# Layer 0's self and neighbour-input products merged into one with 512 moving columns; second transposition one head later

**Trace summary.** The page is one execution under the profiler, slowest core; times in us unless marked ns, Lnnn a source line. Parts: engine busy times, 40 slices in busy tenths (PEclk is TensorE's granted clock), DMA queues, the critical chain, the costliest instruction groups (busy, mean ns, idle before and its releaser), DMA issues.

```text
span 635.9 us, 21274 instructions
## 1 busy us (share of the span) xinstructions
PE 605.3 (95%) x5510; PEld 552.7 (87%) x5510; DVE 559.5 (88%) x2147; ACT 543.2 (85%) x1604; POOL 458.3 (72%) x1000
## 2 busy tenths in 40 slices
PE   3788999999999999999999999999999999999975
PEld 3677999999999999999999999999999999999764
DVE  4789999999999999999999999999999999998763
ACT  3338989889988889998988999888899989888995
POOL 2238878777787877778787777878777787876673
PEclk9899999999999999999999999999999999999999
DMA  5266565556566655655655565665556556665430
GB/s 182 66 174 160 142 168 163 150 136 169 157 161 161 158 145 135 173 157 160 162 151 151 132 175 158 155 166 149 144 139 174 161 151 171 169 150 127 113 84 35
DMA packets 50852, 94.28 MB, mean 148 GB/s; under 512 B 9217, under 2 KB 9218, under 8 KB 50818
## 3 DMA queue, kind: packets, MB, share of 16 engines
q1 hardware_dynamic: 50818, 93.89, 56.3%
HBM read 26.74 MB, written 8.39 MB: 55 GB/s over the span
## 4 chain that ended last, share of the span: by engine, by line
PE 89%; DVE 4%; issue 3%; ACT 3%; POOL 1%; POOLq 0%; DMA 0%; DVEq 0%; ACTq 0%; SPq 0%
PE ps_front L300 48%; PE ps_t L309 17%; PE ps_s L327 10%; PE ps_ctx L343 9%; PE ps_front L309 4%; ACT probs L470 2%; DVE masked L590 1%; DVE y L577 1%; POOL attn L756 0%; DVE kq L716 0%; DVE l_sum L622 0%; ACT attn_t L480 0%; DVE stats L567 0%; DVE out_sb L612 0%; ACT kq L554 0%
## 5 line engine op out<-in xcount | busy, mean ns | idle before, releaser
L756 POOL TENSOR_SCALAR attn<-probs,inv_sum 128x256 f32<-128x256 f32 x512 | 255.6, 513 | 109.5 <-issue 40.8
L470 ACT ACTIVATE probs<-masked,neg_max 128x256 f32<-128x256 f32 x512 | 256.8, 507 | 51.7 <-POOL neg_max L746 51.3
L590 DVE CUSTOM_DVE_ANT_0 masked<-ps_s,mask 128x256 f32<-128x256 f32 x512 | 193.6, 415 | 25.3 <-PE ps_s L327 17.1
L309 PE MATMUL ps_t<-ident,attn 128*128 128x128 f32 x1024 | 155.8, 274 | 7.1 <-ACT attn_t L480 5.3
L480 ACT ACTIVATE attn_t<-ps_t 128x512 f32<-128x512 f32 x256 | 151.2, 591 | 0.5 <-PE ps_t L309 0.5
L309 PEld LDWEIGHTS ps_t<-ident,attn 128*128 128x128 f32 x1024 | 116.6, 140 | 21.9 <-issue 14.3
L327 PE MATMUL ps_s<-kq_stack 96*128 96x256 f32 x512 | 119.0, 314 | 0.0
L470 ACT ACTIVATION_READ_ACCUMULATOR probs<-masked,neg_max 128x1 f32 x512 | 100.0, 195 | 0.0
L327 PEld LDWEIGHTS ps_s<-kq_stack 96*128 96x128 f32 x512 | 77.7, 190 | 12.9 <-DVE row_max L590 12.4
L300 PE MATMUL ps_front<-w_hi,h1t_hi 128*128 128x256 f32 x256 | 76.2, 298 | 6.2 <-DVE h1t_lo L651 6.2
L300 PE MATMUL ps_front<-w_hi,h1t_lo 128*128 128x256 f32 x256 | 73.0, 285 | 0.0
(11 more groups left out here) (75 smaller groups left out, 1506.1 us busy)
## 6 DMA issues: line engine op xcount, KB each, us to landing
kq_stack<-kq SPq DMA_DIRECT2D x384, 128.0 KB, 2.7
x_sb<-x SPq DMA_DIRECT2D x32, 256.0 KB, 2.8
adjt_sb<-adjt SPq DMA_DIRECT2D x32, 256.0 KB, 4.3
adjq_sb<-adjq SPq DMA_DIRECT2D x32, 256.0 KB, 2.8
mask<-adjq_sb SPq DMA_DIRECT2D x32, 256.0 KB, 2.3
out<-out_sb SPq DMA_DIRECT2D x32, 256.0 KB, 2.8
w_raw<-w SPq DMA_DIRECT2D x1, 512.0 KB, 4.2
w_raw<-wo SPq DMA_DIRECT2D x1, 256.0 KB
```

What stands on the lines that cost most here:

```text
L309: last = nc.tensor.transpose(dst[:, f, t * P:t * P + P], src[:, t, f * P:f * P + P], ident[:, :])
L470: last = nc.scalar.activation(probs[p][:, t, :], masked[p][:, t, :], ACT.Exp, bias=neg_max[:, p, t:t + 1], scale=SCALE2, accum_out=row_sum ...
L590: last = v.tensor_tensor_reduce(out=masked[p][:, t, :], in0=ps_s[p][:, t, :], in1=mask[m][:, t, :], scale=1.0, scalar=LOWEST, op0=ALU.mult ...
L756: last = gp.tensor_scalar(attn[p][:, t, :], probs[p][:, t, :], inv_sum[:, p, t:t + 1], 0.0, ALU.mult, ALU.add)
```

**Starting point.**

- time, median of 3: 638.3 us
- span of the profiled execution: 635.9 us
- PE busy: 605.3 us (95%), 5510 matmuls
- VectorE (DVE) busy: 559.5 us (88%)
- ScalarE (ACT) busy: 543.2 us (85%)
- GpSimd (POOL) busy: 458.3 us (72%)
- DMA: 148 GB/s on average
- chain that ended last: PE 89%, DVE 4%, issue 3%, ACT 3%, POOL 1%
- PE's waits: 9.7 us for y, 6.2 us for h1t_lo, 5.3 us for attn_t, 0.4 us for h2t_lo, others under 2 us each, all in a few places

**Task.**

```python
# x, adj: (32, 256, 256) float32; 8 heads of 32 columns
h = relu(layernorm(x))
deg = adj.sum(-1, keepdims=True)
agg = adj @ h / maximum(deg, 1e-6)
x = x + relu(concat([h, agg], 2) @ W0.T)            # layer 0
h = relu(layernorm(x))
q, k, v = h @ Wq.T + bq, h @ Wk.T + bk, h @ Wv.T + bv   # split into heads
s = (q @ k.T) * 32**-0.5 * (adj + adj)              # per head
x = x + (softmax(s) @ v) @ Wo.T + bo                # layer 1
```

**Change tried.** The two products with W0 become one: for each of its twelve steps one block of h1t is loaded, and 512 columns (256 of the self half of W0, 256 of the neighbour half) pass it. The 512 columns of row block t go to one PSUM bank, so two banks, now one tensor `ps_pair`, are filled together; they are the former `ps_front[1]` and `ps_front[2]`. In PE's list the merged product stands at head 3, where neither product stood, ahead of the context of head 4. The transposition of y2 goes from head 4 to head 5 and into `ps_front[0]`; its high part (ScalarE) goes from head 4 to head 5, its low part (VectorE) from head 5 to head 6. The copy `self_part` on ScalarE goes from head 6 to head 4, behind `nbr_in`'s high part, and `nbr_in`'s low part on VectorE waits for it too. High and low parts become halves of one tensor, which changes only how they are named elsewhere in the diff.

```diff
@@ -133,14 +132,16 @@
         probs = [sb(f"probs{p}", [P, T, N]) for p in range(2)]
         attn = [sb(f"attn{p}", [P, T, N]) for p in range(2)]
         attn_t = sb("attn_t", [P, H, T, N])
-        ctxt = (sb("ctxt_hi", [P, T, N], F32R), sb("ctxt_lo", [P, T, N], F32R))
+        ctxt = sb("ctxt", [P, 2, T, N], F32R)
         out_sb = [sb(f"out_sb{p}", [P, T, F]) for p in range(2)]
 
 
         ps_s = [ps("ps_s0"), ps("ps_s1")]
         ps_t = [ps("ps_t0"), ps("ps_t1")]
         ps_ctx = ps("ps_ctx")
-        ps_front = [ps(f"ps_front{r}") for r in range(3)]
+        ps_front0 = ps("ps_front0")
+        ps_pair = ctx.enter_context(nc.psum_tensor("ps_pair", [P, 2, T, 256], F32))
+        ps_front = [ps_front0, ps_pair[:, 0, :, :], ps_pair[:, 1, :, :]]
 
 
         s_weights_first, s_weights = sem("s_weights_first"), sem("s_weights")
...
@@ -297,8 +298,18 @@
                 for o in range(T):
                     for c in range(T):
                         for n, (a, b) in enumerate(PARTS):
-                            last = mm(dst[:, o, :], stationary[a][:, first_s + c, o * P:o * P + P],
-                                      moving[b][:, first_m + c, :],
+                            last = mm(dst[:, o, :], stationary[:, a, first_s + c, o * P:o * P + P],
+                                      moving[:, b, first_m + c, :],
+                                      start=(c == 0 and n == 0), stop=(c == T - 1 and n == len(PARTS) - 1))
+                return last
+
+            def self_and_nbr_in():
+
+                for t in range(T):
+                    for c in range(T):
+                        for n, (a, b) in enumerate(PARTS):
+                            last = mm(ps_pair[:, t, :, :], h1t[:, a, c, t * P:t * P + P],
+                                      W[:, b, W0 + c:W0 + c + T + 1:T, :],
                                       start=(c == 0 and n == 0), stop=(c == T - 1 and n == len(PARTS) - 1))
                 return last
 
...
@@ -364,7 +375,7 @@
                         m = shifted(i, -2)
 
                         wait_count(pe, s_ctx_lo, m, 1, 1)
-                        bank_read(pe, (s_self_copied, shifted(m, 4)),
+                        bank_read(pe, (s_h2t_lo, shifted(m, 3)),
                                       (s_v_copied, shifted(m, 2)),
                                       (s_added, shifted(m, -1)))
                         product(ps_front[0], ctxt, W, first_m=WO).then_inc(s_out, 1)
...
@@ -381,16 +392,6 @@
 
                         wait_count(pe, s_attn_copied, m, H, H)
                         context(m, 1).then_inc(s_ctx, 1)
-                    if g == 5 and there(i, 3):
-                        m = shifted(i, 3)
-
-                        if at_start(m, 0):
-                            pe.wait_ge(s_w_lo, 1)
-                        wait_count(pe, s_h1t_lo, m, 1, 1)
-                        bank_read(pe, (s_v_copied, shifted(m, -2)),
-                                      (s_added, shifted(m, -5)),
-                                      (s_self_copied, shifted(m, -1)))
-                        product(ps_front[0], h1t, W, first_m=W0).then_inc(s_self, 1)
                     if g == 7 and there(i, 2):
                         m = shifted(i, 2)
 
...
@@ -443,15 +444,16 @@
                         bank_read(pe, (s_l0_sum, shifted(m, -1)),
                                       (s_q_lo, shifted(m, -2)),
                                       (s_nbr_in_lo, shifted(m, -1)))
-                        product(ps_front[1], h1t, W, first_m=W0 + T).then_inc(s_nbr_in, 1)
-                    if g == 4 and there(i, 2):
+                        bank_read(pe, (s_k_lo, shifted(m, -2)))
+                        self_and_nbr_in().then_inc(s_nbr_in, 1)
+                    if g == 5 and there(i, 2):
                         m = shifted(i, 2)
 
                         wait_count(pe, s_y2, m, 1, 1)
-                        bank_read(pe, (s_h1t_lo, shifted(m, 1)),
-                                      (s_k_lo, shifted(m, -1)),
+                        bank_read(pe, (s_v_copied, shifted(m, -1)),
+                                      (s_added, shifted(m, -4)),
                                       (s_h2t_lo, shifted(m, -1)))
-                        transposed(ps_front[2], y2).then_inc(s_y2t, 1)
+                        transposed(ps_front[0], y2).then_inc(s_y2t, 1)
             run(pe, iteration)
 
         @block.scalar
...
@@ -497,13 +499,6 @@
                         wait_count(act, s_ctx, m, 1, -1)
                         nc.scalar.activation(v_sb[m[1] % 2][:, :, :], ps_front[0][:, :, :], copy)\
                           .then_inc(s_v_copied, 1)
-                    if g == 6 and there(i, 3):
-                        m = shifted(i, 3)
-
-                        wait_count(act, s_self, m, 1, 1)
-                        wait_count(act, s_l0_sum, m, 1, 0)
-                        nc.scalar.activation(self_part[:, :, :], ps_front[0][:, :, :], copy)\
-                          .then_inc(s_self_copied, 1)
                     if g == 7 and there(i, 2):
                         m = shifted(i, 2)
 
...
@@ -518,8 +513,8 @@
                         m = shifted(i, 3)
 
                         wait_count(act, s_y1t, m, 1, 1)
-                        wait_count(act, s_self, m, 1, 0)
-                        nc.scalar.activation(h1t[0][:, :, :], ps_front[2][:, :, :], ACT.Relu)\
+                        wait_count(act, s_nbr_in, m, 1, 0)
+                        nc.scalar.activation(h1t[:, HI, :, :], ps_front[2][:, :, :], ACT.Relu)\
                           .then_inc(s_h1t_hi, 1)
                         if at_start(m, 0):
 
...
@@ -530,14 +525,17 @@
 
                         wait_count(act, s_nbr_in, m, 1, 1)
                         wait_count(act, s_nbr, m, 1, 0)
-                        nc.scalar.activation(nbr_in[0][:, :, :], ps_front[1][:, :, :], copy)\
+                        nc.scalar.activation(nbr_in[:, HI, :, :], ps_pair[:, :, 1, :], copy)\
                           .then_inc(s_nbr_in_hi, 1)
-                    if g == 4 and there(i, 2):
+                        wait_count(act, s_l0_sum, m, 1, 0)
+                        nc.scalar.activation(self_part[:, :, :], ps_pair[:, :, 0, :], copy)\
+                          .then_inc(s_self_copied, 1)
+                    if g == 5 and there(i, 2):
                         m = shifted(i, 2)
 
                         wait_count(act, s_y2t, m, 1, 1)
                         wait_count(act, s_v, m, 1, 0)
-                        nc.scalar.activation(h2t[0][:, :, :], ps_front[2][:, :, :], ACT.Relu)\
+                        nc.scalar.activation(h2t[:, HI, :, :], ps_front[0][:, :, :], ACT.Relu)\
                           .then_inc(s_h2t_hi, 1)
                     if g == 6 and there(i, 2):
                         m = shifted(i, 2)
...
@@ -667,24 +665,25 @@
                         m = shifted(i, 3)
 
                         wait_count(dve, s_nbr_in_hi, m, 1, 1)
-                        v.tensor_tensor(nbr_in[1][:, :, :], ps_front[1][:, :, :], f32(nbr_in[0][:, :, :]), ALU.subtract)\
+                        wait_count(dve, s_self_copied, m, 1, 1)
+                        v.tensor_tensor(nbr_in[:, LO, :, :], ps_pair[:, :, 1, :], f32(nbr_in[:, HI, :, :]), ALU.subtract)\
                          .then_inc(s_nbr_in_lo, 1)
                         if at_start(m, 0):
 
                             dve.wait_ge(s_w_hi, 2)
                             v.tensor_tensor(w_lo[:, WQ:, :], w_raw[:, WQ:, :], f32(w_hi[:, WQ:, :]), ALU.subtract)\
                               .then_inc(s_w_lo, 1)
-                    if g == 5 and there(i, 2):
+                    if g == 6 and there(i, 2):
                         m = shifted(i, 2)
 
                         wait_count(dve, s_h2t_hi, m, 1, 1)
-                        v.scalar_tensor_tensor(h2t[1][:, :, :], ps_front[2][:, :, :], 0.0, f32(h2t[0][:, :, :]),
+                        v.scalar_tensor_tensor(h2t[:, LO, :, :], ps_front[0][:, :, :], 0.0, f32(h2t[:, HI, :, :]),
                                                ALU.max, ALU.subtract).then_inc(s_h2t_lo, 1)
                     if g == 5 and there(i, -1):
                         m = shifted(i, -1)
 
                         wait_count(dve, s_ctx_hi, m, 1, 1)
-                        v.tensor_tensor(ctxt[1][:, :, :], ps_ctx[:, :, :], f32(ctxt[0][:, :, :]), ALU.subtract)\
+                        v.tensor_tensor(ctxt[:, LO, :, :], ps_ctx[:, :, :], f32(ctxt[:, HI, :, :]), ALU.subtract)\
                          .then_inc(s_ctx_lo, 1)
                     if g == 5 and there(i, 3):
                         m = shifted(i, 3)
```

More of the change, by code:

```diff
@@ L21 @@
 LOWEST = -3.0e38
-PARTS = ((0, 0), (0, 1), (1, 0))
+HI, LO = 0, 1
+PARTS = ((HI, HI), (HI, LO), (LO, HI))
 K_LO, K_HI, Q_HI, Q_LO = range(4)
@@ L97, in build @@
         w_raw = sb("w_raw", [P, 12, 256])
-        w_hi, w_lo = sb("w_hi", [P, 12, 256], F32R), sb("w_lo", [P, 12, 256], F32R)
-        W = (w_hi, w_lo)
```

(26 more changed lines are left out.)

**Forecast.** The prediction took TensorE to bound the kernel (busy 605.3 of 635.9 us). Per element 3.9 + 0.6 - 0.2 = 4.3 us, over some 29 elements 125 us, gave 638 + 125 = 763 us, range 715 to 795.

**After the run.** Run time went up by 31.5%.

| | before | after |
|---|---|---|
| time, median | 638.87 us (637.91 to 639.62) | 840.06 us (838.77 to 844.08) |
| ratio | | 1.3155, interval 1.3114 to 1.3196 |
| span of the profiled execution | 635.9 us | 836.9 us |
| PE busy | 605.3 us (95%) | 688.4 us (82%) |
| granted clock, mean | 0.997 | 0.910 |

A forecast was written before the change was run, and what follows sets the result against it.

The forecast's parts named there:

- TensorE's work covers the split of h2t before, and not after: Between context and Q: about 2.3 us of TensorE work left against a 6.4 us chain; wait before Q 3.4 to 4.1 us.
- The wait of the merged product for h1t_lo: At the start of the merged product: it comes up at about 310.3, h1t_lo ended at 310.86; another 0.6 us per element.
- The saving of 12 matmuls per element: In the products with W0: twelve fewer matmuls and loads, no fewer columns, worth at most about 0.2 us per element.
- The number of elements that pay, and the price of each: Over the whole kernel: 4.3 us more for each of some 29 full elements, 125 us in all.
- The strongest way to the other side: ScalarE and VectorE run ahead, hiding the waits; only 32 times 0.15 us saved, 633 us; chance of faster 0.04.

**Why the prediction was wrong in size.**

The direction and the main mechanism were right. The kernel is slower because its engines run their lists in order, and the change put the merged product ahead of the context and the transposition of y2 one head later. With 24 narrow matmuls in place of the 12 wide ones, in the changed order, the kernel took 842.05 us against 840.06: the loss of 201 us does not need the wide matmul. With both moves undone and the merging kept it took 681.47 us, so the order accounts for 159 us and what else came with the merging for 42; with either move undone alone it took 747.2 us. The step that failed is the price of TensorE's work behind the waits: the forecast took the matmuls of Q and K to be as fast as before, and at a granted clock that fell to 0.50 they took 58 us longer in all, of which 56 us came back when throwaway matmuls held the clock up. The predicted 763 us and its upper end of 795 were too low by 77 and 45 us, step by step:

- **TensorE's work covers the split of h2t before, and not after: right.** The prediction left 2.3 us of TensorE work between ScalarE's context copy and Q, put the chain over ScalarE and VectorE at 6.4 us, and so a wait at 3.4 to 4.1 us. The chain measured 6.42 us (413.44 to 419.86). TensorE's time from the start of the context to Q was 6.37 us with the two products in it (2.91 us) and is 7.56 us without them, which makes 7.56 - (6.37 - 2.91) = 4.10 us of loss. The prediction took 3.9. It had the whole wait before Q, though; the trace has 1.56 us of idle time one head earlier, at the transposition that needs ScalarE's attention copy, and 1.89 us before Q.
- **The wait of the merged product for h1t_lo: right.** Predicted 0.6 us, as the product comes up before VectorE has written h1t_lo. The transposition before it starts at 408.11 and takes 0.35 us start to start, the product starts at 409.10: 0.64 us.
- **The saving of 12 matmuls per element: smaller.** Predicted up to 0.2 us in the sum (and 0.15 us where the other outcome was priced), from no row; no run shows a saving of that size. The merged product takes 2.87 us, the two before took 1.50 + 1.41 = 2.91, and 24 narrow ones in the changed order 2.93. A 512-column step takes 0.239 us and a 256-column step 0.117 to 0.122: twice the columns, twice the time. The Trainium skill, "TensorE: Matmul & The Clock Gate", section "Back-to-back issue gap", gives a matmul by itself its columns at 2.4 GHz plus 2.5 ns; an estimate by that page saves 12 x 2.5 ns = 0.03 us. The trace agrees in size, with 0.04 to 0.06 us, though both step times here are longer than the 216 and 109 ns of that rule. For a sustained stream the same section has about 131 ns at 512 columns, and the 239 ns of these fp32r matmuls do not bear that out.
- **The number of elements that pay, and the price of each: a little low.** The prediction took 4.3 us for each of 29 "full" elements, 125 us. Measured it is 4.10 + 0.64 - 0.04 = 4.70 us. The spans differ by 201 us; without the 58 us of the next step 143 us are left, which is 30.4 elements at 4.70 us. The waits for h2t_lo and for h1t_lo occur 32 times each, but the first and the last elements do not lose the full amount.
- **The clock: the term that was missing, and the largest error.** The sum priced each matmul after the waits as before them, and gave no reason for it. Behind idle stretches of 1.56 and 1.89 us, with 0.8 us of work between, the granted clock fell to 0.50 (1.2 GHz of 2.4), and the 24 matmuls of Q and K took 4.46 us where they had taken 2.82. Over all 32 elements they took 149.0 us against 91.1: 58 us. With 16 throwaway matmuls in the second wait the clock stayed at 1.00 over Q and K, they took 2.91 us (93.3 us over all elements), and the kernel took 787.36 us instead of 840.06. That is inside the predicted 715 to 795 us, with Q starting as late as in the changed kernel (7.55 us after the start of the context). The Trainium skill, the same page, section "Loop structure matters more than you think", contrasts a loop with a long wait for a DMA in front of every matmul, which runs cold, with one whose matmuls follow at once and stay warm. The trace agrees in kind, with 0.50 without the throwaway matmuls and 1.00 with them, though the waits here are only 1.56 and 1.89 us and are for ScalarE and VectorE.

In the middle of the kernel the terms add up: Q and K took 1.90 us more there on average, 4.70 + 1.90 = 6.60 us, and the mean distance of 27 elements grew from 18.57 to 25.21 us, by 6.64.

- **The strongest way to the other side (ScalarE and VectorE far enough ahead to hide the waits, 633 us): did not happen.** ScalarE itself idled 3.48 us per element for the context. It cannot run ahead of a copy that is next in its list.

What is still open: with both moves undone 42 us remain. In that trace ScalarE idles 1.23 us per element until the merged product is complete, as nbr_in's high part can't start at the half, and the self copy stands ahead of the next attention copy for 0.47 us. TensorE then idles 0.89 us for that attention copy. These are the likely causes, argued from the trace; neither was isolated. To release the neighbour half of the columns first would not help in this layout, since each of the two banks holds both halves of a row block: the Trainium skill, "PSUM — Partial Sum Buffer", section "PSUM bank collisions raise a hardware error", has it that two engines may not touch one bank and quadrant at once. No run here shows such a collision. The first bank is complete after six of the twelve matmuls, so a release by row block would keep to that; no run tries it.

**What to carry to other kernels.**

Before work is moved in the list of the busiest engine, look at what it was covering: here a stretch of 5.23 us of TensorE work between two dependent points hid a chain of 4.82 us over two other engines, with only 0.41 us to spare, and the change took 2.9 us out of that stretch. Merging two products also merges their consumers' waits. And when a forecast puts waits like the 1.56 and 1.89 us of this case into a TensorE-bound loop, price the matmuls behind them at the low clock as well, as one of the cases.

**What the runs showed of the hardware.**

- In the steady part the granted clock fell to 0.50 behind waits of 1.56 and 1.89 us, and was back at 0.95 in the window from 423.50 to 424.30 us. The fall came only after the first matmuls behind the second wait: the clock was 0.81 on average from 419.80 to 420.40, and 0.50 from 420.40 to 422.00. Useless matmuls in one of the two gaps kept it up, and saved 52.7 us of 840.
- With the merged product alone put back behind the context, the clock stayed at 1.00 over one element's Q and K (2.91 us from 311.45) and fell to 0.50 in the next one's (4.32 us from 332.69, the clock at 0.50 from 334.00 to 337.00), behind the same wait of 1.89 us. Of the 32 elements 16 took more than 4 us for Q and K and 16 took 2.9; the mean clock was 0.957. So the same wait can be followed by either clock, from one element to the next, and one look at one element does not tell what it costs.
- fp32r matmuls of 512 columns take twice the time of those with 256 (0.239 against 0.117 to 0.122 us a step), although they have half as many weight loads per column: the loads did not show in the time of either.
